# The first and last image of a four-layer attention stack fitted beside their neighbours' groups

## What was changed

Image 7's layer 3 becomes a layer of its own in the plan, `LAST3` = 4: it has other buffers (its input in `xb` as before, its normalised image in `ha`, its values in `vT2`), so its normalisation, Q/K pieces, values and first maxima are placed in the groups (3,1), (3,2) and (3,3) of image 6, and image 6's output projection in (4,0). At the beginning the plan of image 0 is written anew: the values of layer 2 in the first gap alternate with the maxima of (2,0); image 1's channel attention is placed in (2,0) and (2,1) of image 0, its layer 1 between (2,1) and (2,2), its output, normalisation, Q/K pieces and values of layer 2 in (2,2), (2,3) and its own (2,0). There `vT2` still holds image 0's values for heads 4 to 7, so image 1's values are computed in halves of 128 channels ("v0", "v1"). Image 0's output projection of layer 2 moves into image 1's (2,0). In `plans`, an "invert" that has more than one event that uses a side bank between it and its "finish" is moved to just behind the first of them, in all turns. The loop runs over the same images as before.

```diff
-STEPS = {1: KC // HPT, 2: KC, 3: KC}
+LAST3 = 4
+STEPS = {1: KC // HPT, 2: KC, 3: KC, LAST3: KC}
...
+def beside(pieces, others):
+    return [x for i, piece in enumerate(pieces)
+            for x in [piece] + others[i * len(others) // len(pieces):(i + 1) * len(others) // len(pieces)]]
...
-    first = ([gap([("load",)] + channel_attention(True) + rest0 + split_operand(1, 0) + side(1, "v", 2))] + layer1
-             + [gap(after_layer1())] + [layer2_begins(spread(0, 20, late2))])
-    second = (layer2(False, True) + [gap(out2)] + layer1 + [gap(after_layer1())]
-              + [layer2_begins(spread(0, 20, late2))])
+    early_halves, late_halves = (side(2, f"v{half}", KC // HPT) for half in range(T))
+    maxima2 = [("max", 2, 0, a) for a in range(MAXIMA[2])]
+    first = [gap([("load",)] + channel_attention(True) + rest0 + split_operand(1, 0) + side(1, "v", 2))] + layer1 \
+        + [gap(cut(out1 + early2) + beside(cut(side(2, "v", KC // 2)), maxima2) + [("split", 2, 0), ("maxrow", 2, 0)])]
+    chain0 = channel_attention(True)[len(normalise(0)):] + rest0 + split_operand(1, 0) + side(1, "v", 2)
+    second = [(2, 0, [(0, ("load",))] + spread(0, 14, late2)
+               + at((9, 10, 11, 12, 13, 15, 16, 18, 19, 20, 21), normalise(0)) + spread(22, 32, chain0[:6]),
+               [(2, 1, 0, 32, 0, 23), rows(2, 1, 27), (2, 2, 0, 8, 24, 31)]),
+              (2, 1, spread(0, 26, chain0[6:]),
+               [(2, 2, 8, 32, 0, 17), rows(2, 2, 19), (1, 0, 0, 8, 24, 27), rows(1, 0, 31), (1, 1, 0, 8, 28, 31)]),
+              (1, 0, [], [rows(1, 1, 3), (2, 3, 0, 8, 0, 7)]),
+              (1, 1, [], [(2, 3, 8, 16, 0, 7)]),
+              (2, 2, at((12, 13, 14, 15, 16), out1[:T * NQ + 1])
+               + at((17, 17, 18, 18, 19, 21, 24, 28, 29, 30, 31), out1[T * NQ + 1:]),
+               [(2, 3, 16, 32, 0, 15), rows(2, 3, 19)]),
+              (2, 3, spread(0, 14, early2) + spread(14, end, early_halves),
+               [(2, 0, 0, 32, 14, 29), rows(2, 0, 31)])]
+    third = [(2, 0, [(0, ("reload",))] + spread(0, 14, late2) + spread(14, 18, late_halves) + spread(18, end, out2),
+              [(2, 1, 0, 32, 0, 23), rows(2, 1, 27), (2, 2, 0, 8, 24, 31)])]
...
-    end3 = [(3, 2, [], [(3, 3, 8, 32, 0, 23), rows(3, 3, 27)]), (3, 3, [], []), gap(out3)]
-    last2 = (layer2(True, False)
-             + [(3, 0, spread(0, 14, late3) + spread(SCALED, end, out2),
-                 [(3, 1, 8, 32, 0, 23), rows(3, 1, 27), (3, 2, 0, 8, 24, 31)]),
-                (3, 1, [], [(3, 2, 8, 32, 0, 23), rows(3, 2, 27), (3, 3, 0, 8, 24, 31)])] + end3)
-    last3 = ([gap(normalise(3) + early3 + side(3, "v", KC // 2)),
-              (3, 0, spread(0, 20, late3), [(3, 1, 0, 32, 0, 23), rows(3, 1, 27), (3, 2, 0, 8, 24, 31)]),
-              (3, 1, [], [(3, 2, 8, 32, 0, 23), rows(3, 2, 27), (3, 3, 0, 8, 24, 31)])] + end3)
-    return [first, second, steady, last2, last3]
+    last = (layer2(True, False)
+            + [(3, 0, spread(0, 14, late3) + spread(SCALED, end, out2),
+                [(3, 1, 8, 32, 0, 23), rows(3, 1, 27), (3, 2, 0, 8, 24, 31)]),
+               (3, 1, at((1, 2, 3, 4, 5, 8, 11, 15, 16, 17, 18), normalise(LAST3)),
+                [(3, 2, 8, 32, 0, 23), rows(3, 2, 27), (3, 3, 0, 8, 24, 31)]),
+               (3, 2, spread(0, 20, early4), [(3, 3, 8, 32, 0, 23), rows(3, 3, 27), (LAST3, 0, 0, 8, 24, 31)]),
+               (3, 3, spread(0, end, side(LAST3, "v", KC // 2)),
+                [(LAST3, 0, 8, 32, 0, 23), rows(LAST3, 0, 27), (LAST3, 1, 0, 8, 24, 31)]),
+               (LAST3, 0, spread(0, 14, late4) + spread(SCALED, end, out3),
+                [(LAST3, 1, 8, 32, 0, 23), rows(LAST3, 1, 27), (LAST3, 2, 0, 8, 24, 31)]),
+               (LAST3, 1, [], [(LAST3, 2, 8, 32, 0, 23), rows(LAST3, 2, 27), (LAST3, 3, 0, 8, 24, 31)]),
+               (LAST3, 2, [], [(LAST3, 3, 8, 32, 0, 23), rows(LAST3, 3, 27)]), (LAST3, 3, [], []), gap(out4)])
+    return [first, second, third, steady, last]
...
-RUNS = [1, 1, B - 2, 1, 1]
-STEADY = 2
+RUNS = [1, 1, 1, B - 2, 1]
+IMAGES = [-1, 0, 0, 1, B - 1]
+STEADY = 3
...
+        for x in [x for x in plan if x[0] == "finish"]:
+            at, inverted = plan.index(x), plan.index(("invert",) + x[1:]) if ("invert",) + x[1:] in plan else -1
+            after = [i for i in range(at + 1, inverted) if plan[i][0] in ("side", "maxrow", "finish")]
+            if len(after) > 1:
+                plan.insert(after[0] + 1, plan.pop(inverted))
...
-        images = {0: xa, 2: xa, 3: xb}
-        normed = {0: ha, 2: ha, 3: hb}
+        images = {0: xa, 2: xa, 3: xb, LAST3: xb}
+        normed = {0: ha, 2: ha, 3: hb, LAST3: ha}
...
-        vT = {1: vT1, 2: vT2, 3: vT3}
+        vT = {1: vT1, 2: vT2, 3: vT3, LAST3: vT2}
...
+                        elif what in ("v0", "v1"):
+                            half = slice(2 * C + P * int(what[1]), 2 * C + P * (int(what[1]) + 1))
+                            for a in share(range(HPT)):
+                                kt = HPT * piece[3] + a
+                                for t in range(T):
+                                    ins = pe.matmul(side_bank[:, a * P:(a + 1) * P], ha[:, t, kt * P:(kt + 1) * P],
+                                                    wqkv_sb[2][:, t, half], start=(t == 0), stop=(t == T - 1))
```

More of the change, by code:

```diff
@@ L36 @@
 POOLED = 8
-STEPS = {1: KC // HPT, 2: KC, 3: KC}
-MAXIMA = {1: QT * NQ, 2: HPT * QT * NQ, 3: HPT * QT * NQ}
+LAST3 = 4
+STEPS = {1: KC // HPT, 2: KC, 3: KC, LAST3: KC}
+MAXIMA = {1: QT * NQ, 2: HPT * QT * NQ, 3: HPT * QT * NQ, LAST3: HPT * QT * NQ}
 LAG = HPT
@@ L105, in chunks @@
         return 1
-    return {"qk": T, "v": T, "out": 1 if piece[1] == 1 else T, "gram": KC, "keys": T, "mix": T}.get(piece[2], 1)
+    return {"qk": T, "v": T, "v0": 2, "v1": 2, "out": 1 if piece[1] == 1 else T, "gram": KC, "keys": T, "mix": T}.get(piece[2], 1)
+def beside(pieces, others):
+    return [x for i, piece in enumerate(pieces)
+            for x in [piece] + others[i * len(others) // len(pieces):(i + 1) * len(others) // len(pieces)]]
 def cut(pieces):
@@ L121, in group_sequence @@
     end = LAST_PIECE
-    out2, out3 = side(2, "out", T * NQ), side(3, "out", T * NQ) + [("store",)]
+    out2, out3 = side(2, "out", T * NQ), side(3, "out", T * NQ) + [("store", 3)]
     out1 = after_layer1(False)
@@ L179, in group_sequence @@
                   [(2, 1, 8, 32, 0, 23), rows(2, 1, 27), (2, 2, 0, 8, 24, 31)])])
-    end3 = [(3, 2, [], [(3, 3, 8, 32, 0, 23), rows(3, 3, 27)]), (3, 3, [], []), gap(out3)]
-    last2 = (layer2(True, False)
-             + [(3, 0, spread(0, 14, late3) + spread(SCALED, end, out2),
-                 [(3, 1, 8, 32, 0, 23), rows(3, 1, 27), (3, 2, 0, 8, 24, 31)]),
-                (3, 1, [], [(3, 2, 8, 32, 0, 23), rows(3, 2, 27), (3, 3, 0, 8, 24, 31)])] + end3)
-    last3 = ([gap(normalise(3) + early3 + side(3, "v", KC // 2)),
-              (3, 0, spread(0, 20, late3), [(3, 1, 0, 32, 0, 23), rows(3, 1, 27), (3, 2, 0, 8, 24, 31)]),
-              (3, 1, [], [(3, 2, 8, 32, 0, 23), rows(3, 2, 27), (3, 3, 0, 8, 24, 31)])] + end3)
-    return [first, second, steady, last2, last3]
-RUNS = [1, 1, B - 2, 1, 1]
-STEADY = 2
+    out4 = side(LAST3, "out", T * NQ) + [("store", LAST3)]
+    early4, late4 = (split_operand(LAST3, m) + split_operand(LAST3, m + 1) for m in (0, 2))
+    last = (layer2(True, False)
[14 more added lines that the diff above has]
+STEADY = 3
 def flat(pieces):
@@ L224, in plans @@
                     advance(plan)
-                plan += [x for _, x in pending] + flat(cut(pieces))
+                plan += [x for _, x in pending] + flat(pieces if ("max", 2, 0, 0) in pieces else cut(pieces))
                 pending.clear()
-                if at + 1 < len(groups):
+                if at + 1 < len(groups) and groups[at + 1][0] == 1:
                     to = groups[at + 1][:2]
@@ L497, in build @@
         maxpart = {layer: sb(f"maxpart{layer}", [P, QT * HPT, NQ]) for layer in (1, 2)}
-        maxpart[3] = maxpart[2]
+        maxpart[3] = maxpart[LAST3] = maxpart[2]
+        wp_sb[LAST3], wqkv_sb[LAST3] = wp_sb[3], wqkv_sb[3]
         maxima = sb("maxima", [P, QT * HPT, 2])
@@ L611, in run @@
                 if n == STEADY:
-                    with eng.Fori(n - 1, n - 1 + RUNS[n]) as number:
+                    with eng.Fori(IMAGES[n], IMAGES[n] + RUNS[n]) as number:
                         program(b, number)
@@ L615, in run @@
                 else:
-                    program(b, sum(RUNS[:n]) - 1)
+                    program(b, IMAGES[n])
         @block.sync
@@ L636, in program @@
                             sp.wait_ge(h_ready, done)
+                            sp.wait_ge(saved, b.last(SAVES, [("save",)], e))
                         sp.dma_start(xa[:, :, :], image(x, number + 1)).then_inc(x_loaded, 16)
@@ L651, in program @@
                         low = b.after(PIECES, ("side", layer, "qk", m, i))
-                        users = [] if layer == 1 else [(user, NQ * t + NQ - 1) for user in (2, 3)]
```

(31 more changed lines are left out.)

## What the kernel has to compute

```python
# x: (8, 256, 32, 32); n = 1024 positions, 8 heads of 32 channels
# layer 0: attention over channels
h = group_norm(x, 32 groups); q, k, v = split(qkv_w @ h + qkv_b)
attn = softmax(q @ k.T * 32**-0.5)            # per head 32 x 32
x = x + proj_w @ (attn @ v) + proj_b
# layer 1: attention over positions, one head; query, key 32 channels, value 128
query, key_, value = split(Wa @ x)
attn = softmax(query.T @ key_)                # 1024 x 1024
x = (Wo @ (value @ attn.T)) * gamma[0] + x
# layer 2: attention over positions, 8 heads
h = group_norm(x, 8 groups); q, k, v = split(qkv_weight @ h + qkv_bias)
x = x + proj_weight @ (softmax(q.T @ k * 32**-0.5) @ v) + proj_bias
# layer 3: as layer 2, without qkv bias; the residual is the normalised input
xn = group_norm(x, 8 groups)
x = w_out @ attention(w_qkv @ xn) + b_out + xn
```

## Baseline

| what | before |
|---|---|
| median of 3 runs | 3344.45 us |
| the profiled execution's own time | 3339.21 us |
| its span in the profile | 3337.3 us |
| mean granted TensorE clock | 0.926 |
| TensorE busy | 2901.6 us (87%) |
| VectorE busy | 1853.0 us (56%) |
| ScalarE busy | 1553.8 us (47%) |
| GpSimd busy | 2336.4 us (70%) |

### One profiled run, no edit

How to read it: one execution, slowest core, us unless ns; L and a number is a source line. 1 busy time by engine, 2 the same in 40 slices (tenths; PEclk the granted TensorE clock), 3 DMA queues, 4 the chain that set the end, 5 groups by cost and what they waited for, 6 DMA issues and landing times.

```text
span 3337.3 us, 46964 instructions
## 1 busy us (share of the span) xinstructions
PE 2901.6 (87%) x12840; PEld 1431.4 (43%) x12840; DVE 1853.0 (56%) x3293; ACT 1553.8 (47%) x2794; POOL 2336.4 (70%) x781
## 2 busy tenths in 40 slices
PE   5678868999989998999989998999989999886686
PEld 3334334454445444554435444554445444432332
DVE  0255227556665666566664666566665667662461
ACT  1225323545554455545554455545554455553153
POOL 2228524868886787778876787778886788988087
PEclk8779877999999999999999999999999999998698
DMA  1150033331441334332440334332440334330320
GB/s 57 28 71 27 11 51 53 53 49 29 52 84 19 40 53 66 53 49 39 52 80 13 40 53 66 53 49 39 52 81 12 40 52 65 41 40 1 57 34 14
DMA packets 74159, 151.71 MB, mean 45 GB/s; under 512 B 9073, under 2 KB 10609, under 8 KB 73906
## 3 DMA queue, kind: packets, MB, share of 16 engines
q1 hardware_dynamic: 73906, 148.56, 28.9%
HBM read 20.46 MB, written 16.78 MB: 11 GB/s over the span
## 4 chain that ended last, share of the span: by engine, by line
PE 54%; POOL 14%; issue 13%; DMA 6%; DVE 5%; ACT 5%; SPq 1%; POOLq 0%; ACTq 0%; DVEq 0%
POOL acc L756 13%; PE psum L1210 12%; PE psum L1232 9%; PE psum L1181 9%; PE psum L1132 4%; PE psum L1156 4%; PE psum L1140 3%; DVE maxpart L972 3%; PE psum L1228 3%; DMA Q<-lo 3%; DMA K<-hi 3%; ACT prob L853 2%; PE psum L1253 2%; PE psum L1074 2%; ACT ha L780 1%
## 5 line engine op out<-in xcount | busy, mean ns | idle before, releaser
L756 POOL TENSOR_TENSOR acc<-acc,prob 128x2048 f32<-128x2048 f32 (+1 forms) x480 | 1870.0, 3896 | 202.9 <-ACT prob L853 171.6
L972 DVE TENSOR_REDUCE maxpart<-psum 128x1 f32<-128x512 f32 x2176 | 1404.1, 683 | 881.7 <-PE psum L1181 853.0
L853 ACT ACTIVATE prob<-psum 128x512 f32<-128x512 f32 x2176 | 1224.2, 596 | 1040.0 <-PE psum L1210 1003.8
L1210 PE MATMUL psum<-Q,K 104*128 104x512 f32 x2048 | 1080.8, 530 | 112.1 <-ACT prob L853 58.7
L1181 PE MATMUL psum<-K,Q 96*128 96x512 f32 x2048 | 860.4, 430 | 61.8 <-DMA K<-hi 49.6
L1210 PEld LDWEIGHTS psum<-Q,K 104*128 104x128 f32 x2048 | 396.0, 194 | 817.9 <-ACT prob L853 423.1
L756 POOL TENSOR_TENSOR acc<-prob 128x2048 f32<-128x2048 f32 (+1 forms) x80 | 312.2, 3903 | 601.7 <-ACT prob L853 316.3
L1232 PE MATMUL psum<-prob,vT 128*32 128x512 f32 x4096 | 581.7, 628 | 0.0
L1181 PEld LDWEIGHTS psum<-K,Q 96*128 96x128 f32 x2048 | 413.3, 202 | 216.7 <-issue 83.9
L1232 PEld LDWEIGHTS psum<-prob,vT 128*32 128x32 f32 x4096 | 102.2, 111 | 209.1 <-ACT prob L853 115.9
L1253 PE MATMUL psum<-acc,ones 128*32 128x512 f32 x640 | 93.6, 659 | 84.8 <-POOL acc L756 84.8
(11 more groups left out here) (110 smaller groups left out, 1969.6 us busy)
## 6 DMA issues: line engine op xcount, KB each, us to landing
Q<-hi SPq DMA_DIRECT2D x128, 256.0 KB
K<-hi SPq DMA_DIRECT2D x128, 256.0 KB
Q<-lo SPq DMA_DIRECT2D x64, 256.0 KB
K<-lo SPq DMA_DIRECT2D x64, 256.0 KB
xa<-in_x SPq DMA_DIRECT2D x8, 1024.0 KB, 8.4
scratch<-xa SPq DMA_DIRECT2D x8, 1024.0 KB, 4.1
xb<-scratch SPq DMA_DIRECT2D x8, 1024.0 KB, 4.9
out<-hb SPq DMA_DIRECT2D x8, 1024.0 KB, 5.4
```

The lines of the kernel that those rows point to most:

```text
L756: pool.tensor_tensor(total, first if a == 1 else total, this, ALU.add).then_inc(added, 1)
L853: act.activation(prob[STEP_STARTS.slot(b, start)][:, j, :], score_bank[(SCORES.rank[b.n][e] - 1) % SCORE_BANKS], ACT.Exp, scale=1.0 if lay ...
L972: dve.tensor_reduce(maxpart[layer][:, a // NQ, a % NQ:a % NQ + 1], bank, AX_X, ALU.max).then_inc(max_free, 1)
L1210: pe.matmul(score_bank[(r - 1) % SCORE_BANKS], left, right, start=True, stop=True).then_inc(score_full, 1)
```

## Forecast, written ahead of the run

Stretches at beginning and end where TensorE has no scores to issue during normalisation, Q/K pieces, stacking DMAs and maxima were taken as the bound. Savings 88 + 112 = 200, less 12: 3344 - 188 = 3156 us, range 3130 to 3200.

## On the chip

Faster: a run takes 4.1% less time than it did.

| what | before | after |
|---|---|---|
| median | 3341.7 us (4 runs, 3331.81 to 3347.55) | 3203.6 us (4 runs, 3200.72 to 3209.68) |
| ratio to before | | 0.9592, 95% interval 0.9563 to 0.9621 |
| the profiled execution's own time | 3339.21 us | 3209.68 us |
| its span | 3337.3 us | 3207.9 us |
| TensorE busy | 2901.6 us | 2847.0 us |

The kernel is 138 us faster by the medians and 129 us by the two profiles. The forecast was 3156 us, with 3200 as its upper bound: the direction was right, and the gain too large by 48 us.

A forecast was written before the change was run, and what follows sets the result against it.

The forecast's parts named there:

- The end: Image 6's second group of layer 3 to image 7's first: three groups take 115 us as in the loop, not 203; saving 88 us.
- The beginning: Image 0's last group of layer 1 to image 1's first of layer 2: 445 us before, ending at 472; saving 112 us.
- the 12 us that the prediction took back for latencies: Deducted from the 200 us sum for latencies that the crowded channel attention group can't hide, leaving 188 us.
- The first gap and the group behind it: Beginning: first group of layer 2 comes at 267 less 8 us, as maxima fill the time of the values; 121 us.
- The group with the channel attention, (2,1): Beginning: this group holds the whole channel attention; 65 us, 38 plus 27 for extra products and their dependent chain.
- The three groups of layer 2 after it: Beginning, after layer 1's two groups: 115 us as in the loop, plus 10 for out1's chain and the halved values.
- The softer case against: Beginning: the crowded group and low clock give back half of its gain, for 3205 us; no separate chance given.
- The other case against: Loop: moved inversion holds VectorE, six turns each lose over 30 us, time ends at 3350; no separate chance given.

## Review

### Why the prediction was right at the end and too high at the beginning

**The main cause of the gain.** The kernel before had stretches at its beginning and its end without a running group (a group is four heads, or the one of layer 1, by 512 queries; (2,1) is group 1 of layer 2), in which an image's norm, Q/K pieces, transfers and maxima followed one another. The change puts this work beside groups. At the end that shortens the way from image 6's first group of its last layer to the last group of all from 348.5 to 262.3 us, 86 us. With this part alone the kernel took 3258.3 us (0.9758 of before). The beginning, from the end of image 0's layer 1 to the end of image 1's first group of layer 2, goes from 444.6 to 395.9 us, 49 us; TensorE is busy for 29 us less there, at a mean granted clock of 0.85 and not 0.81, and idle for 20 us less. Both together make 3203.6.

**The end: right in mechanism and size.** The prediction set three groups at 115 us, since three groups of the loop carry exactly the same side work. They took 115.4. 88 us were forecast and 86 came: 90 in these groups, where it had been 205.1, less 3 in the group before them that took the normalisation (40.3 us, 37.1 before).

**The beginning: right in direction, 63 us too optimistic, 112 forecast and 49 measured.** This is the step that failed, and the 12 us that the prediction took back for latencies were too few to cover it. Here no stretch of the old trace had the same load, and three terms of the sum were put together:

- *The first gap and the group behind it: forecast at 121 us, 148.0 measured.* 8 us were taken off because values and maxima now alternate. With the old order restored the kernel took 3204.7 us, the same, and the first scores came at 217.4 us (219.6 in the changed kernel). The first maximum needs the last stacked K rows, and behind that the 32 reductions take 19.3 us of VectorE in the old order and 21.3 alternating. 2 us more are the reading of a 4 us window: the group ended at 269.3 us in the kernel before, not at 267. 9.8 us are channel attention pieces placed into this group, for which the sum had nothing: with them left out the group ended 138.2 us after layer 1. The other 7 over the 131.1 of before are 2.4 in the gap itself (81.2 us to the first scores after 78.8) and some 5 in the group, which also carries the normalisation; these 5 were not split further.
- *The group with the channel attention, (2,1): forecast at 65, 73.6 measured.* The 27 us for the channel attention itself were not the fault: with it left out this group took 52.8 us, so it costs 20.8 there, and 30.6 with the part in the group before. The base of 38 was: the group also carries layer 1's Q/K pieces, its values and 16 maxima of layer 1, and without channel attention it is 15 us longer than a plain group. About half of the 15 is TensorE waiting for that chain, 6.2 us for layer 1's stacked K and 1.6 for its row maxima, with the channel attention or without it.
- *The three groups of layer 2 after it: forecast at 125, 151.5 measured.* Nearly all of it is (2,3), 66.3 us where a loop group takes 39. It holds the next image's first Q/K pieces, their transfers, half of the values and all 32 maxima, which the loop spreads over two groups. They form a chain. The chain of work that ended last in the changed kernel, from 410 to 475 us (start, length, what):

```profile
416.74 7.29 DMA Q<-lo
...
431.10 0.70 ACT hi L846
431.82 0.76 DVE lo L983
...
433.88 9.07 DMA K<-hi
443.08 1.19 PE psum L1232 x2
...
455.29 1.90 DVE maxpart L1016 x3
457.23 0.50 PE psum L1232
457.73 0.99 PE psum L1284 x8
458.73 0.43 PE psum L1261
459.16 0.47 PE psum L1232 x2
459.63 0.89 PE psum L1192 x8
460.76 0.26 PE psum L1232
461.03 1.90 DVE maxpart L1016 x3
...
469.55 0.59 ACT max_rows L872
470.15 3.44 DMA Q<-max_rows
473.73 0.76 PE psum L1261
```

ScalarE takes the group's first scores at 410.8 us. The last Q/K piece is split at 431 (the piece before it waited 4.7 us on ScalarE for its buffers, which an earlier transfer, `Q<-lo`, was reading), its transfers have landed at 443, the reductions run from 443.9 to 468.1, the row maxima are in place at 473.6, and the next group's first scores come at 474.6. That is 20 + 13 + 24 + 7 = 64 us in series. The reductions, and TensorE and VectorE (first and third busy time) while they run:

```profile
L1016 DVE TENSOR_REDUCE maxpart<-psum x32: 681/682/692, 443.9 to 467.4; 128x1 f32<-128x512 f32 x32
```

```profile
444.00:450.00 6.00, 6.00 (x28) 3.15 (x26) 4.21 (x7) 1.80 (x3) 4.54 (x1) 0.76 0.00 0
450.00:456.00 6.00, 5.77 (x29) 3.15 (x28) 5.22 (x10) 2.98 (x6) 4.27 (x1) 1.00 0.00 0
456.00:462.00 6.00, 5.78 (x29) 3.38 (x30) 5.22 (x9) 2.68 (x5) 4.82 (x2) 1.00 0.00 0
462.00:468.00 6.00, 5.59 (x28) 2.93 (x27) 5.23 (x9) 2.91 (x7) 4.61 (x2) 1.00 0.00 0
```

The next group needs all 32 reductions. Alone they ran in 19.3 us in the kernel before; here they share TensorE with this group's own scores and values, TensorE is busy for 23.1 of 24 us and VectorE for 19.9, and the chain lies on TensorE for most of it. So both engines are close to their limit in these 24 us, while in the 13 us before them, until the transfers have landed, TensorE is busy for only 1.3. By the page "VectorE: DVE Perf Modes" of the Trainium skill, section "The TRN2 errata — SBUF-src ops pay a fixed extra latency per instruction", a VectorE operation out of PSUM takes 120 cycles and one per element at 0.96 GHz: an estimate of 658 ns each. The trace's 682 ns is 4% above it. One after another that estimate would be 21.1 us for 32; the trace of before decides, where they began 0.60 us apart and took 19.3.

Two traces agree with the chain, though neither run's time can tell it from noise. With transfers of a quarter of the size the reductions began at 437.2 and the stretch shrank by 6.8 us (3201.7 us in all). With the maxima placed four slots later TensorE's wait shrank from 11.6 to 7.4 us, but the stretch stayed at 64.4 (3200.9 us): a shorter wait at one engine is no gain where the chain is the same. In that run TensorE issued 92 matmuls and not 112 during the reductions, and they took as long, 23.9 us after 24.2; but the granted clock was 0.86 there and not 0.94, so what sets these 24 us is not shown.

**What the prediction could have checked.** Its 334 us for the beginning would have had to hold what TensorE does there. The trace of before has TensorE busy for 341.5 of 445 us at a mean clock of 0.81, more than 334 in itself, so the forecast needed a much higher clock, and the sum says nothing of one. The changed kernel has 312.2 of 396 at 0.85. Into 334 us that would fit only at 93% busy, with the first gap, where no group can run, inside them.

**The channel attention: cheaper in its old place.** Left out, it saved 16.4 us in the kernel before and 33.9 in the changed one; by the traces 17.7 and 30.6. It keeps TensorE busy for 29 us in either place. Before, part of it stood in image 0's last group of layer 2, which had no maxima and kept its 35.9 us with or without it, and the group before that one fell by only 17.7 us for 25.8 of work. In the new place, beside groups that carry maxima, values and transfers, nearly all of it is paid. The prediction saw the extra work but not that the old place hid it.

**The softer case against came true in its number, and in its reason only in part.** The prediction named 3205 us for a crowded group and a low clock that give back half of the beginning's gain, and left it outside its range. 3203.6 came, with 63 of 112 us given back. But the group that it called crowded, the one with the channel attention, missed its term by only 8.6 us; the most crowded one was (2,3), 27 us longer than a loop group, where the sum had 10 us for all three groups together. The granted clock was 0.84 to 0.86 in (2,1), (2,2) and (2,3) of the changed kernel, and 0.97 in the three groups at the end; what that costs no run separates. That the number fits so closely is luck. The other case against, that the moved inversion costs time in every turn of the loop, did not come: the loop's list is unchanged, and its six turns took 2239.5 us after 2234.7, among 2229 to 2242 in all profiles.

What stays open: the 2 us by which the run with short transfers was faster, against 7 in its trace, are too few to be told from noise; what sets the 24 us of the reductions in (2,3), and what the lower clock costs there, is not separated; and the 129 us between the profiles against 138 between the medians come from runs that differ by 9 to 16 us in themselves.

### What to carry to other kernels

When idle stretches are filled, look for a stretch of the old trace that already carries the planned load, and take its length; that forecast the end to 2 us. Where there is none, write out both limits for every group: the sum of each engine's work, and the chain from the first piece to what the next group needs (pieces, transfers, reductions, rows). A chain that fits across two groups becomes the length of one when it is put into one. Read where a stretch ends from the instruction and not from a window: 4 us windows cost 2 us here.

### What the runs showed that was not expected

VectorE sets the pace of maxima that stand alone, even at the lower clock. Before, the 32 maxima in the first gap ran like this (TensorE's matmuls and weight loads, VectorE, ScalarE, GpSimd, then the granted clock):

```profile
190.00:216.00 26.00, 19.66 (x36) 9.49 (x36) 19.96 (x36) 0.58 (x1) 0.00 (x0) 0.51 0.02 3
```

In the changed kernel, with the values' matmuls between them:

```profile
192.00:216.00 24.00, 19.33 (x63) 12.10 (x61) 19.83 (x36) 2.93 (x5) 0.00 (x0) 0.86 0.00 0
```

The granted clock was 0.51, near the lower of its two levels (1.2 GHz), where TensorE issued the maxima alone (with 4 small matmuls behind them) and waited for VectorE to empty the banks (29 times, 9.3 us of its weight loads in all); it was 0.86 with 63 matmuls in 24 us instead of 36 in 26. VectorE was busy for 19.96 and 19.83 us, and the first scores came no earlier. A faster clock was granted, and it gained nothing: what TensorE still waited for was VectorE (13 times, 6.1 us). The page "TensorE: Matmul & The Clock Gate" of the Trainium skill, section "Loop structure matters more than you think", says of VectorE copying a result out of PSUM that it "doesn't break PE warmth". That is drawn for a copy behind dense matmuls; here one reduction of 677 ns stood behind every 512-column matmul, and the 0.51 of the row decides: in that stretch the clock stayed low.
